# A token tower in float32: embedding flag and store waits, router bias product, table loads and last copies rearranged

**Profiler page.** One profiled execution on the slowest core, in us unless ns is written; L12 is line 12 of the kernel. 1 busy time (PEld: TensorE's weight loads), 2 busy tenths in 40 slices (PEclk: granted clock), 3 DMA queues, 4 the chain that ended last, 5 costly groups with the idle time before them and its releaser, 6 DMA issues.

```text
span 2008.3 us, 28866 instructions
## 1 busy us (share of the span) xinstructions
PE 1825.2 (91%) x8486; PEld 1455.4 (72%) x8486; DVE 1756.4 (87%) x2271; ACT 1479.1 (74%) x2647; POOL 680.1 (34%) x439
## 2 busy tenths in 40 slices
PE   5427769998779999999999999999999999999998
PEld 3414546666558888888888888788888888888886
DVE  7516778886469999999999999899999999999997
ACT  2116658877668888888888888688888888888886
POOL 4260026665122333333333333233333333333330
PEclk9957769999559999999999999999999999999999
DMA  7510000000023333332333333223333233332331
GB/s 210 146 43 1 1 1 1 0 0 1 27 108 128 108 131 117 118 131 105 130 123 112 131 109 125 105 104 131 114 121 131 104 131 123 112 131 107 128 122 46
DMA packets 105256, 191.45 MB, mean 95 GB/s; under 512 B 13558, under 2 KB 86246, under 8 KB 88550
## 3 DMA queue, kind: packets, MB, share of 16 engines
q1 hardware_dynamic: 103166, 186.77, 26.8%
q0 software_dynamic: 2048, 4.20, 0.7%
HBM read 179.40 MB, written 11.53 MB: 95 GB/s over the span
## 4 chain that ended last, share of the span: by engine, by line
PE 70%; DVE 0%; issue 0%; ACT 0%; DVEq 0%; ACTq 0%
PE f_ps_h L1891 12%; PE f_ps_h L1893 12%; PE f_ps_h L1892 12%; PE f_ps_y L1902 11%; PE f_ps_y L1904 11%; PE f_ps_y L1903 11%; PE f_ps_y L1917 0%; DVE s_lo L1847 0%; DVE scaled L1841 0%; PE f_ps_h L1928 0%; ACT act_out L1802 0%; DVE h L1865 0%; ACT y_t L1826 0%; DVEq L1723 0%; PE f_ps_h L1873 0%
## 5 line engine op out<-in xcount | busy, mean ns | idle before, releaser
L1802 ACT ACTIVATE act_out<-f_ps_h,b_t 128x512 f32<-128x512 f32 x1024 | 648.8, 686 | 257.9 <-PE f_ps_h L1893 257.8
L1841 DVE TENSOR_TENSOR scaled<-act_out,c_row 128x1024 f32<-128x1024 f32 x512 | 752.6, 1470 | 42.3 <-ACT act_out L1802 41.8
L1847 DVE TENSOR_TENSOR s_lo<-scaled,s_hi 128x1024 fp32r<-128x1024 f32 x512 | 673.4, 1315 | 0.1
L1810 ACT ACTIVATE s_hi<-scaled 128x1024 fp32r<-128x1024 f32 x512 | 541.6, 1058 | 2.3 <-DVE scaled L1841 1.5
L1705 POOL CAST w_hi<-w_raw 128x512 fp32r<-128x512 f32 x128 | 199.4, 1558 | 913.7 <-PE f_ps_y L1904 898.6
L1902 PE MATMUL f_ps_y<-s_hi,w_hi 128*128 128x512 f32 x1024 | 398.8, 389 | 3.0 <-DVE s_lo L1847 3.0
L1891 PE MATMUL f_ps_h<-x_hi,w_hi 128*128 x1024 | 399.6, 390 | 2.1 <-DVE h L1865 1.5
L1892 PE MATMUL f_ps_h<-x_lo,w_hi 128*128 x1024 | 398.9, 390 | 0.0
L1893 PE MATMUL f_ps_h<-x_hi,w_lo 128*128 x1024 | 398.9, 390 | 0.0
L1904 PE MATMUL f_ps_y<-s_hi,w_lo 128*128 128x512 f32 x1024 | 398.5, 389 | 0.0
L1903 PE MATMUL f_ps_y<-s_lo,w_hi 128*128 128x512 f32 x1024 | 398.4, 389 | 0.0
(11 more groups left out here) (218 smaller groups left out, 1575.3 us busy)
## 6 DMA issues: line engine op xcount, KB each, us to landing
c_row<-comb_rows SPq DMA_DIRECT2D x128, 1024.0 KB, 4.8
w_raw<-in_w SPq DMA_DIRECT2D x256, 128.0 KB, 4.3
by_slot<-b_zeros SPq DMA_DIRECT2D x1, 3072.0 KB, 13.7
b_gauss_s<-by_slot SPq DMA_DIRECT2D x12, 256.0 KB, 5.3
mixed_rows<-b_mixed SPq DMA_DIRECT2D x12, 256.0 KB, 2.3
out<-h SPq DMA_DIRECT2D x8, 256.0 KB, 4.5
cent<-in_centers SPq DMA_DIRECT2D x1, 1536.0 KB
neg_prec<-in_logvar SPq DMA_DIRECT2D x1, 1536.0 KB
```

Source lines behind the costliest of these rows:

```text
L1802: last = act.activation(act_out[:, r % 2, c, :], ps_h[:, r % 2, c, :], ACT.Gelu, bias=b1_t[:, c, bass.ds(e, 1)])
L1810: act.activation(s_hi[:, r % RING], scaled[:, r % RING], ACT.Copy).then_inc(hi_ready, 1)
L1841: dve.tensor_tensor(scaled[:, r % RING], act_out[:, r % 2], c_row[:, k, g * GT:(g + 1) * GT].unsqueeze(1).broadcast_to([P, HC, GT]), ALU.m ...
L1847: dve.tensor_tensor(s_lo[:, r % RING], scaled[:, r % RING], s_hi[:, r % RING].bitcast(F32), ALU.subtract).then_inc(lo_ready, 1)
```

**Starting point.**

| what | value |
|---|---|
| median of three runs | 2006.9 us |
| the profiled execution: its own time, and its span | 2010.18 us, 2008.3 us |
| TensorE, VectorE, ScalarE, GpSimd busy | 91%, 87%, 74%, 34% of the span |
| granted TensorE clock, mean of the execution | 0.944 of full |
| 0 to 98 us | embedding by block |
| 109 to 508 us | front and attention |
| 509 to 588 us | route |
| 588 to 1294 us, 1298 to 2003 us | the experts' two sweeps |
| ScalarE's table loads | 7, each 1.28 us: L382, L892, L1178, L1471, L1472, and L1802 twice |

**Reference program.**

```python
h = tok_embed(x, position)          # weights exp(-(pos - center)^2 / 2 var) over 3072 centers, top 10, mix of rows
h = h + attention(layernorm(h))     # latent attention, 8 heads, causal over 256 positions
xn = layernorm(h)
logits = xn @ router_w + router_b   # 64 experts
probs = softmax(logits); top_w, top_idx = top_k(probs, 42); top_w = softmax(top_w)
h = h + sum over the 42 chosen experts of top_w[e] * (gelu(xn @ w1[e] + b1[e]) @ w2[e] + b2[e])
```

**Change tried.** Five edits. The flag is read into registers inside `embed_by_block`, and the test in `embed_general` uses those registers. The wait for the stores of the mixed rows goes from the end of `embed_by_block` to the head of the gather in `front` (and into the body that is passed over). The router bias is one product of one row with 4 x 64 columns for a group of four tiles, ahead of the wait for `x_s`. Table loads: a Sqrt at the end of `attend`, the Exp one of `route` behind the first `norm`, a Gelu ahead of the experts' loop. The last copies of a sweep each wait for their own group, and TensorE begins the next sweep after half the additions.

```diff
@@ embed_by_block
+        def load_flag(eng, name):
+            eng.wait_ge(flag_ready, 1)
+            flag_of[name] = eng.value_load(flag[0:1, 0:1], min_val=0, max_val=P)
@@ gpsimd
-            for k in range(HRING):
-                pool.wait_ge(stored[k], 16 * (LOADS // HRING))
+            load_flag(pool, "pool")
@@ scalar, behind its last copy
+            load_flag(act, "act")
@@ vector
+            dve.wait_ge(flag_summed, 1)
+            dve.tensor_copy(flag[:], ps_a[0:1, 2 * TILES:2 * TILES + 1]).then_inc(flag_ready, 1)
             for i in range(LOADS):
+                if i == HRING:
+                    load_flag(dve, "dve")
                 dve.wait_ge(mixed_ready, i + 1)
                 ...
-            dve.wait_ge(flag_summed, 1)
-            dve.tensor_copy(flag[:], ps_a[0:1, 2 * TILES:2 * TILES + 1])
@@ tensor, behind its last product
+            load_flag(pe, "pe")
@@ embed_general
-            with eng.If(eng.value_load(flag[0:1, 0:1], min_val=0, max_val=P) > 0):
+            with eng.If(flag_of[name] > 0):
+                for k in range(HRING):
+                    eng.wait_ge(stored[k], 16 * STORES_OF)
                 body(eng)
@@ front, gpsimd
+            for k in range(HRING):
+                pool.wait_ge(stored[k], 16 * STORES_OF)
             for t in range(TILES):
                 pool.indirect_dma_start(h[:, t, :], None, mixed_rows,
@@ attend, scalar
             all_steps(act, step)
+            act.activation(warm[:], rowsum[:, 0, 0:1], ACT.Sqrt)
             copy_mv(UNITS - 4)
@@ route, scalar
             act.activation(root[:], shifted[:], ACT.Sqrt).then_inc(rooted, 1)
-            act.activation(warm[:], shifted[:, 0:1], ACT.Exp, scale=0.0)
             ...
             norm(0)
+            act.activation(warm[:], shifted[:, 0:1], ACT.Exp, scale=0.0)
             copy_x(0)
@@ route, tensor
                     b = q % 2
+                    after(pe, exp_one, q - 1)
+                    pe.matmul(ps_l[:, b, 0:QT * EXPERTS], ones_row[:],
+                              rb[:].unsqueeze(1).broadcast_to([1, QT, EXPERTS]), start=True, stop=False)
                     pe.wait_ge(x_copied, q + 1)
-                    after(pe, exp_one, q - 1)
                     for k in range(QT):
-                        of_tile = ps_l[:, b, k * EXPERTS:(k + 1) * EXPERTS]
-                        pe.matmul(of_tile, x_s[:, b, k * P:(k + 1) * P], rw[:], start=True, stop=False)
-                        last = pe.matmul(of_tile, ones_row[:], rb[:], start=False, stop=True)
+                        last = pe.matmul(ps_l[:, b, k * EXPERTS:(k + 1) * EXPERTS], x_s[:, b, k * P:(k + 1) * P], rw[:],
+                                         start=False, stop=(k == QT - 1))
@@ experts, scalar
+            act.activation(warm[:], ident[:, 0:1], ACT.Gelu)
             act.wait_ge(y_added, GROUPS)
             ...
-                act.wait_ge(summed, start + STEPS)
                 for g in range(GROUPS):
+                    hold(act, summed, start + (STEPS - GROUPS + g + 1))
                     act.activation(y_t[:, g, :], ps_y[:, g, :], ACT.Copy).then_inc(y_copied, 1)
@@ experts, tensor
-                pe.wait_ge(y_added, w * GROUPS + GROUPS)
                 for r in range(BODY):
+                    if r < 2:
+                        pe.wait_ge(y_added, w * GROUPS + (GROUPS - HC + r * HC))
```

More of the change, by code:

```diff
@@ L44 @@
 QUAD = 4
+HRING = 3
+STORES_OF = SLOT_TILES // QUAD // HRING
 LOADS_OF_ATTENTION = 8 + 8 * KV + 4
@@ L142, in lm_tower @@
             source = part("source", [P, TILES], I32)
+            mixed = part("mixed", [P, HRING, QUAD, DIM])
+            stored = [attention.enter_context(nc.semaphore(f"mixed_stored{k}")) for k in range(HRING)]
             w_loaded = attention.enter_context(nc.semaphore("w_loaded"))
@@ L151, in load_weights @@
                                           q_ln, kv_ln, q_hn, k_hn, rope_cos, rope_sin)
-                spent = embed_by_block(nc, tok, pos, centers, logvar, emb, e, ident, ones, ones_row, causal, npos,
-                                       wsum, rsum, source, flag, by_slot, mixed_rows, scattered, load_weights)
-                embed_general(nc, e, h, ident, npos, wsum, rsum, source, mixed_rows, flag, spent)
+                spent, flag_of = embed_by_block(nc, tok, pos, centers, logvar, emb, e, ident, ones, ones_row, causal,
+                                                npos, wsum, rsum, source, flag, by_slot, mixed, mixed_rows, stored,
+                                                scattered, load_weights)
+                embed_general(nc, e, h, ident, npos, wsum, rsum, source, mixed_rows, stored, flag_of, spent)
             with ExitStack() as mid:
@@ L159, in lm_tower @@
                 rms = mid.enter_context(nc.sbuf_tensor("rms", [P, TILES, NH], F32))
-                front(nc, h, ident, ones, w, w_loaded, wsum, rsum, source, mixed_rows, rows_back, qk, v_all, rms)
+                front(nc, h, ident, ones, w, w_loaded, wsum, rsum, source, mixed_rows, stored, rows_back, qk, v_all, rms)
                 attend(nc, h, ident, causal, w["out"], w["k_scale"], qk, v_all, rms, mv)
@@ L219, in embed_by_block @@
 def embed_by_block(nc, tok, pos, centers, logvar, emb, e, ident, ones, ones_row, causal, npos, wsum, rsum, source, flag,
-                   by_slot, mixed_rows, scattered, load_weights):
+                   by_slot, mixed, mixed_rows, stored, scattered, load_weights):
     QUADS = TILES // QUAD
     LOADS = SLOT_TILES // QUAD
-    HRING = 3
     table = e["table"]
@@ L273, in embed_by_block @@
         gauss_t = sb("gauss_t", [P, 2, QUAD * P])
-        mixed = sb("mixed", [P, HRING, QUAD, DIM])
         ps_g = ctx.enter_context(nc.psum_tensor("b_ps_g", [P, 4, 512], F32))
@@ L307, in embed_by_block @@
         mixed_copied = sem("mixed_copied")
-        stored = [sem(f"stored{k}") for k in range(HRING)]
         doubts_ready = sem("doubts_ready")
         flag_summed = sem("flag_summed")
+        flag_ready = sem("flag_ready")
+        flag_of = {}
+        def load_flag(eng, name):
+            eng.wait_ge(flag_ready, 1)
+            flag_of[name] = eng.value_load(flag[0:1, 0:1], min_val=0, max_val=P)
         block = ctx.enter_context(nc.Block(name="by_block"))
@@ L580, in _, with embed_general @@
                 mix(i)
+            load_flag(pe, "pe")
     assert numbers == list(range(numbers[0], numbers[-1] + 1))
-    return range(numbers[0], numbers[-1] + 1)
-def embed_general(nc, e, h, ident, npos, wsum_out, rsum_out, source, mixed_rows, flag, spent):
+    return range(numbers[0], numbers[-1] + 1), flag_of
+def embed_general(nc, e, h, ident, npos, wsum_out, rsum_out, source, mixed_rows, stored, flag_of, spent):
     RING = 4
@@ L619, in embed_general, with engine_program @@
         block = ctx.enter_context(nc.Block(name="g_embed"))
-        def engine_program(eng, body):
-            with eng.If(eng.value_load(flag[0:1, 0:1], min_val=0, max_val=P) > 0):
+        def engine_program(eng, name, body):
+            with eng.If(flag_of[name] > 0):
+                for k in range(HRING):
+                    eng.wait_ge(stored[k], 16 * STORES_OF)
                 body(eng)
@@ L656, in body @@
                 act.wait_ge(rows_out, 16)
-            engine_program(act, body)
+            engine_program(act, "act", body)
         @block.gpsimd
@@ L671, in _ @@
             pool.sem_clear(spent)
-            engine_program(pool, body)
+            engine_program(pool, "pool", body)
         @block.vector
@@ L710, in body @@
                     step(t, t % RING)
-            engine_program(dve, body)
+            engine_program(dve, "dve", body)
         @block.tensor
@@ L742, in body, with front @@
                 step(TILES, 0)
-            engine_program(pe, body)
-def front(nc, h, ident, ones, w, w_loaded, wsum, rsum, source, mixed_rows, rows_back, qk, v_all, rms):
+            engine_program(pe, "pe", body)
+def front(nc, h, ident, ones, w, w_loaded, wsum, rsum, source, mixed_rows, stored, rows_back, qk, v_all, rms):
     QUADS = TILES // QUAD
@@ L1115, in attend @@
         mv_ring = sb("a_mv_ring", [P, 4, 2])
+        warm = sb("a_warm", [P, 1])
         ps_s = ctx.enter_context(nc.psum_tensor("ps_s", [P, HEADS, SEQ], F32))
@@ L1732, in experts @@
         b1_t = sb("b1_t", [P, HC, EXPERTS])
+        warm = sb("f_warm", [P, 1])
         act_out = sb("act_out", [P, 2, HC, GT])
```

**After the run.** Slower: a run takes 0.51% more time than it did.

The kernel after the change takes 2019.24 us (median, 2016.07 to 2020.77), the kernel before 2008.44 us on the same chips; the ratio is 1.0051 with a 95% interval of 1.004 to 1.0062. It is 0.5% slower, where 1988 us had been forecast. Yet its experts begin 22.5 us earlier. First the first slices and the costliest TensorE groups of the page after: line, work and count, then busy us and mean ns of one, then the idle time before.

A forecast was written before the change was run, and what follows sets the result against it. The kernel was taken as a row of stages with barriers, the expert sweeps bound by TensorE and unchanged. Savings of 11 + 4 + 1.5 + 2.4 = 18.9 us gave 1988 us, range 1982 to 1996 us.

The forecast's parts named there:

- The expert sweeps themselves, bound by TensorE, stay as they are: Experts' loop: its products keep their time, so what earlier stages save reaches the end; no saving or loss counted.
- Router, 11 us from the bias product: Router: one wide bias product replaces four small ones; six groups save 1.0 us each, the first two 2.5 us each.
- The two table loads at the router's head: Head of the router: two table loads of 1.28 us each, of which about 1.5 us go.
- Embedding to gather, 4 us: From the embedding's last instruction to the first gather 11.2 us pass; an estimated 4 us go and reach the end.
- Sweep ends, 1.8 us between the sweeps and 0.6 us at the end: TensorE waits 4.3 us between sweeps; early copies and fewer additions ahead save 1.8 us there, 0.6 us at the end.
- The rival named in the forecast: Less busy TensorE in the router leaves experts at half clock some 50 us: 25 us lost, 2013 us; chance of slower 0.03.

**Why the prediction was wrong.**

The main cause of the measured outcome: a new tensor of four bytes a partition, allocated ahead of the experts' tensors for an early Gelu table load, moved `s_hi` and `s_lo` by 32 bytes against the tensors allocated ahead of them, `x_hi`, `x_lo` and the weights among them, and the starts of the experts' 6144 products went from 226.7 to 232.2 ns apart. 6144 x 5.5 ns is 34 us; between two forms of the changed kernel that differ in this place alone the experts differ by 33.5 us (1450.1 and 1416.6 us). With this tensor allocated behind the others and nothing else altered, the changed kernel took 1986.36 us instead of 2019.24 us; with an unused tensor in the same spot, the kernel before took 2042.15 us instead of 2009.63 us.

- **"The expert sweeps themselves, bound by TensorE, stay as they are": this step failed.** The inner loop's instructions did stay, and TensorE was busy throughout at a granted clock of 1.00 before and after. But the experts to the end took 1450.1 us instead of 1420.1 us. The change has the line `warm = sb("f_warm", [P, 1])` ahead of `act_out`, which the shortened diff above leaves out, and the new tensor was read as a table load only, not as a shift of every tensor allocated after it.
- **What the shift does, as far as the runs go.** Shifted by 2048 bytes, the same tensors cost nothing (1987.39 us). With `act_out` and `scaled` in their old places and only `s_hi`, `s_lo` and `y_t` shifted by 32 bytes, the loss is whole (2020.57 us). With `x_hi`, `x_lo`, the weights and all that is allocated between them and `s_hi` shifted by the same 32 bytes too, it is gone (1987.37 us). So it is not the start of a tensor by itself that counts, but how `s_hi` and `s_lo` lie against one or more of those others: TensorE's own operands, or `c_row` and `b1_t`, which VectorE and ScalarE read. Not every distance counts: the weights of one product start at 0, 512, 1024 or 1536 bytes within 2048 by their indices in the kernel, the moving operands at 0, and the kernel before ran at 226.7 ns all the same.
- **The longer distance is no property of one product.** By the page's means five of the six kinds of product are slower, those that read the unmoved `x_hi` and `w_hi` among them (395 instead of 390 ns). And the kernel before, with every tensor in its old place, has the longer distance too, for a few us at the head of the second sweep:

```profile
1298.82 0.40 PE L1892 MATMUL f_ps_h<-x_lo,w_hi 128*128 x1
...
1301.13 0.39 PE L1893 MATMUL f_ps_h<-x_hi,w_lo 128*128 x1
...
1307.97 0.39 PE L1902 MATMUL f_ps_y<-s_hi,w_hi 128*128 128x512 f32 x1
1308.20 0.39 PE L1903 MATMUL f_ps_y<-s_lo,w_hi 128*128 128x512 f32 x1
1308.43 0.39 PE L1904 MATMUL f_ps_y<-s_hi,w_lo 128*128 128x512 f32 x1
```

From 1298.82 to 1301.13 us ten distances make 2.31 us, 231 ns each, all of products with `x_hi` and `x_lo`, while no other engine has an instruction but ScalarE its table load at 1300.22 us. So neither the moved tensors nor a clash with ScalarE's or VectorE's work is needed for the longer distance. From the first products with `s_hi` and `s_lo` on, at 1307.97 us, the kernel before is at 227 ns and, but for one step, stays there to the sweep's last steps. The kernel after has the same 231 ns at the same place (1290.48 to 1292.78 us), and its products with `s_hi` and `s_lo` do not bring it down. What the shift decides is which of two paces the loop keeps. No run shows what holds the loop at either, which of the tensors ahead `s_hi` and `s_lo` must lie alike to, or what moving them by more than 32 and less than 2048 bytes would do; the mechanism stays open.
- **Ports and lines.** The Trainium skill, "SBUF — State Buffer", section "Who interferes with whom", says that TensorE reads through two ports of its own, one for the moving operand and one for the weights, and never waits on anyone. The trace agrees in that the longer distances have no releaser; but they depend on where tensors lie. The same page of the Trainium skill, section "Specifications (TRN2)", gives lines of 16 bytes with a penalty at each new line. By that rule the shift would change nothing, as 32 bytes are two whole lines; the measured 5.5 ns a product decide against it as the whole account.
- **Router, 11 us from the bias product: right, a little small.** With the new tensor placed last and the small bias products put back, the kernel took 1998.56 us: 11.2 us more than a form with the wide product on the same chip, 12.2 us more than another on another chip. The group's period went from 7.53 to 6.26 us, where 6.5 us had been assumed, and the pace did pass to ScalarE and VectorE, busy for 7.80 and 7.71 us of 8. The first three groups follow each other even faster, 4.3, 5.2 and 5.9 us apart instead of 7.33. The wide product took 1.22 us, where under 1.1 us had been estimated; it cost nothing, as TensorE still waits 1.03 us for `x_s` behind it. The two table loads at the router's head, forecast at 1.5 us, brought 1.3 us, as the router without the wide product shows (79.3 to 78.0 us). Together the forecast for the router was 12.5 us, and it became 13.3 us shorter (79.3 to 66.0 us).
- **Embedding to gather, 4 us: right, too small.** The stretch from the last copy to the first gather shrank from 11.9 to 6.7 us, 5.2 us. No run separates the flag's read from the moved wait for the stores.
- **Sweep ends, 1.8 us between the sweeps and 0.6 us at the end: right, a little small.** Between the sweeps 2.1 us went (4.7 to 2.6 us), and from the last product to the end of the execution 0.9 us (8.16 to 7.24 us). TensorE was said to wait from 1294.2 to 1298.48 us; its last product starts at 1293.77, and from 1294.85 to 1296.8 us it turns the results, so not all of that stretch was a wait. With the new tensor placed last, where the products run at the old distance, the experts to the end took 1416.6 us instead of 1420.1 us.
- **Sum.** The forecast saved 18.9 us; with the tensor placed last the change saves 23.3 us (1986.36 against 2009.63 us). All four terms came out at or near their size, three of them too small, and only the loss in the experts put the time on the other side.
- **The rival named in the forecast,** a half clock that lasts into the experts for some 50 us, did not occur. TensorE was less busy in the router (6.68 instead of 7.04 us of 8, both at a granted clock of 0.50), but in both kernels the products' distance fell from 0.43 to 0.23 us some 4 us after the experts' first instruction, and the granted clock was 1.00 from 576 us on.

**What to carry to other kernels.**

A diff that allocates a tensor, however small, also moves every tensor allocated after it: look at what follows it, and put small late additions behind the large operands of the busiest loop; here 2048 bytes in place of four did as well (1987.39 us). When the same instructions at the same granted clock show longer means in the page, and the count of products in a stretch falls without idle time, compare the tensors' places before looking for a wait. Products that are small and many are worth merging where TensorE sets the pace: here the four bias products of a group became one, and 11 to 12 us went in eight groups at half clock.

**What the runs showed of the hardware.**

- Products of 512 columns in two-part float32, one after the other on a busy TensorE at a granted clock of 1.00, run at one of two paces: 226.7 ns apart in the steady loop when `s_hi` and `s_lo` start alike with `x_hi`, `x_lo` and the weights within 2048 bytes, 232.2 ns when they start 32 bytes off. The difference is 2.4%, in both sweeps, and has no idle time and no releaser in the profile.
- The longer distance also stands where no tensor has moved: 231 ns for the first products of the second sweep, in both kernels.
- ScalarE's table load is 1.28 us in every row. In the loop over the sweeps it stood once in each sweep before; with a Gelu ahead of the loop it stands once in all, at 565.63 us, 0.04 us ahead of TensorE's first instruction there.
- At the half clock (0.50) the bias product of 1 x 256 columns takes 1.22 us as a pair of instructions. A small pair of 64 columns takes 0.62 us from start to start where those with `rw` and with `rb` alternate; four pairs with `rw` in a row take 1.97 us. So four times the columns took twice the time.
